# A ring of four state tiles instead of six in the selective-scan stage of a two-layer decoder

**Profile.** The page is one execution under the profiler, slowest core; times in us unless marked ns, Lnnn a source line. Parts: engine busy times, 40 slices in busy tenths (PEclk is TensorE's granted clock), DMA queues, the critical chain, the costliest instruction groups (busy, mean ns, idle before and its releaser), DMA issues.

```text
span 3058.8 us, 29404 instructions
## 1 busy us (share of the span) xinstructions
PE 2748.9 (90%) x8882; PEld 1503.4 (49%) x8882; DVE 1971.4 (64%) x3924; ACT 1104.2 (36%) x2014; POOL 641.3 (21%) x569
## 2 busy tenths in 40 slices
PE   6878888788848878799999999999999999899998
PEld 2333333333236644455544555455544555478886
DVE  3996987969974445668863878278845878223222
ACT  4435325344322312145532555145523554121111
POOL 0643534516401034511101111011101111000000
PEclk9998988989969989999999999999999999999999
DMA  3111111111131113110012000200011001400000
GB/s 116 55 48 56 63 42 63 69 42 49 35 110 55 46 44 129 57 40 15 15 37 74 14 18 16 81 25 18 15 47 64 14 18 37 159 28 28 28 14 14
DMA packets 67391, 145.10 MB, mean 47 GB/s; under 512 B 8115, under 2 KB 24755, under 8 KB 66230
## 3 DMA queue, kind: packets, MB, share of 16 engines
q1 hardware_dynamic: 56310, 106.15, 10.5%
q0 software_dynamic: 5472, 21.01, 1.8%
q10 hardware_dynamic: 5472, 16.32, 1.5%
HBM read 113.77 MB, written 29.69 MB: 47 GB/s over the span
## 4 chain that ended last, share of the span: by engine, by line
PE 62%; DVE 18%; issue 10%; POOL 5%; ACT 2%; DMA 1%; SPq 0%; DVEq 0%; POOLq 0%; ACTq 0%
PE bank L474 35%; PE bank L758 7%; POOL h L1465 3%; PE bank L713 3%; PE bank L772 3%; DVE h L1156 3%; PE bank L773 3%; PE bank L776 3%; DVE sm L1388 2%; DVE p L1399 1%; DVE val L1327 1%; PE bank L594 1%; PE bank L801 1%; PE bank L802 1%; PE bank L698 1%
## 5 line engine op out<-in xcount | busy, mean ns | idle before, releaser
L1465 POOL TENSOR_TENSOR h<-du,Bb 128x1024 f32<-128x1024 f32 x128 | 306.2, 2395 | 188.4 <-DVE h L1161 173.4
L1156 DVE TENSOR_TENSOR_SCAN h<-bank,h 128x512 f32<-128x512 f32 x256 | 297.8, 1203 | 22.7 <-POOL h L1465 15.1
L883 ACT ACTIVATE bank<-dt,A 128x512 f32<-128x512 f32 x256 | 176.1, 691 | 329.4 <-DVE h L1156 329.0
L1005 ACT ACTIVATE p<-bank,sm,rq 128x512 f32<-128x512 f32 x256 | 199.0, 777 | 208.0 <-DVE sm L1392 208.0
L474 PE MATMUL bank<-pT,v 128*128 128x512 f32 x512 | 237.7, 608 | 2.9 <-ACT pT L828 2.9
L191 POOL TENSOR_SCALAR rstd<-mv 128x1 f32<-128x1 f32 x96 | 28.3, 295 | 1002.7 <-DVE mv L185 1002.7
L474 PE MATMUL bank<-xT,wxq 128*128 128x512 f32 x512 | 230.6, 593 | 3.2 <-ACT xT L828 3.2
L758 PE MATMUL bank<-woh,oT 128*128 128x512 f32 x512 | 225.0, 601 | 9.4 <-DMA woh<-in_Wo 7.4
L1520 POOL TENSOR_TENSOR rq<-rq,mhalf 128x4 f32<-128x4 f32 x64 | 65.5, 1024 | 790.8 <-DVE rq L1379 790.8
L474 PE MATMUL bank<-kr,q 128*128 128x512 f32 x512 | 230.6, 593 | 0.0
L594 PE MATMUL bank<-h,ident 128*128 128x512 f32 x256 | 151.5, 675 | 87.3 <-DVE h L1161 86.9
(11 more groups left out here) (199 smaller groups left out, 5136.9 us busy)
## 6 DMA issues: line engine op xcount, KB each, us to landing
Bb<-bc_dram SPq DMA_DIRECT2D x32, 512.0 KB, 3.7
Cb<-bc_dram SPq DMA_DIRECT2D x32, 512.0 KB, 3.8
x_dram<-xo POOLq DMA_DIRECT2D x16, 1024.0 KB, 4.7
xc<-x_dram SPq DMA_DIRECT2D x16, 1024.0 KB, 5.3
woh<-in_Wo SPq DMA_DIRECT2D x64, 256.0 KB, 2.7
idx<-in_idx SPq DMA_DIRECT2D x64, 129.0 KB, 2.1
w_dram<-val SPq DMA_DIRECT2D x64, 129.0 KB, 2.5
xc<-in_x SPq DMA_DIRECT2D x4, 1024.0 KB, 7.3
```

What stands on the lines that cost most here:

```text
L883: act.activation(bank[2 + n][:, :], dt[:, et, :], ACT.Exp, scale=A[:, et, 2 * w + n:2 * w + n + 1]).then_inc(dA_ready, 1)
L1005: act.activation(p4[:, t, :], bank[4 + t][:, :], ACT.Exp, bias=sm4[:, 4 + t:5 + t], scale=rq[:, hh % 2, 1, t:t + 1], accum_out=sm4[:, 8 + ...
L1156: dve.tensor_tensor_scan(h[:, s, n, :], bank[2 + n][:, :], h[:, s, n, :], 0.0, ALU.mult, ALU.add).then_inc(scanned, 1)
L1465: pool.tensor_tensor(h[:, U % HR, :, :], du[:, et:et + 1, :].to_broadcast([P, 2, S]), Bb[:, w % 2, :, :], ALU.mult).then_inc(dBu_ready, 1)
```

**Old kernel.**

- time, median of 3 runs: 3056.57 us (3052.25 to 3060.51)
- the profiled execution's own time: 3060.51 us
- its span: 3058.8 us
- TensorE (PE) busy: 2748.9 us, 90%
- VectorE (DVE) busy: 1971.4 us, 64%
- ScalarE (ACT) busy: 1104.2 us, 36%
- GpSimd (POOL) busy: 641.3 us, 21%
- the scan stage: units from 76.7 us to about 845 us, four chunks

**Reference program.**

```python
x = _layernorm(x + _L0_attn_ref(x, ...))            # linear attention, 16 heads
x = _layernorm(x + _L0_xattn_ref(ctx_1024, x, ...)) # selective scan, gated by x
x = _layernorm(x + _L0_ffn_ref(x, ...))
x = _layernorm(x + _L1_attn_ref(x, ...))
x = _layernorm(x + _L1_xattn_ref(x, ctx_1024, ...))
x = _layernorm(x + _L1_ffn_ref(x, ...))

def _L0_xattn_ref(...):           # batch 4, length 512, 512 inner channels, 16 states
...
    def step(state, inp):
        d, b, c, u = inp
        dA = jnp.exp(d[..., None] * A)
        state = state * dA + (d * u)[..., None] * b[:, None, :]
        y = jnp.einsum('bdn,bn->bd', state, c)
        return (state, y)
    _, ys = jax.lax.scan(step, state0, (dt_t, B_t, C_t, u_t))
    y = jnp.moveaxis(ys, 0, 2)
    y = y + D[None, :, None] * x
    y = y * silu(z)
...
```

**Change tried.** The ring `h` has four slots of two states instead of six. GpSimd's input of unit U then waits for TensorE's addition of unit U-4 instead of U-6. The tiles that are allocated behind `h` move down by 8 KB per partition; nothing else is different.

```diff
--- before.py
+++ after.py
@@ -49,7 +49,7 @@
 UL = NIDX // UNITS // P
 HR5 = 3
 DN = ((0, 4), (4, 8), (8, KF1 - 1), (KF1 - 1, KF1))
-HR = 6
+HR = 4
 SBUF_END = 229344
 LN_EPS = 1e-5
 START = 1
```

**Effect.** New time over old: 1.0063, so slower.

With four slots the kernel takes 3074.82 us (median of 6 runs, 3070.09 to 3079.76), against 3054.91 us (6 runs) for the kernel before: a ratio of 1.0063, with a 95% interval of 1.0047 to 1.008. That is 20 us or 0.6% slower. The instructions and their order on every engine are the same.

What follows compares the result with a forecast made beforehand. TensorE was taken as latest in the first third of a chunk's scan, with VectorE and GpSimd setting the pace behind it. Waits of 2.5 plus collisions of 2.2, about 4.7 us a chunk, 19 us in four, gave 3075 us, range 3062 to 3090.

Steps and rivals of the forecast that it cites:

- two terms: In each chunk's scan: waits of about 2.5 us and collisions of 2.2 us, about 4.7 us a chunk, 19 us in four.
- 10 us of waits: VectorE's scans waiting for GpSimd inputs that TensorE releases late: about 2.5 us a chunk, 10 us in four.
- the collisions: GpSimd's inputs starting at any phase hold up products and key additions: one to three a chunk, 2 to 5 us net.
- TensorE is the latest engine in the first third of each chunk's scan: Six projections between its additions keep TensorE without a gap; unit 7 ends at 331.5 us, releasing GpSimd's input of unit 13.
- Input 11: Released by TensorE's unit 7, done at about 334.0, while scan 11 began at 330.86: 3.2 us late.
- The product of unit 0: VectorE's product started while GpSimd wrote its third input; 3.11 us, half again and more above the others.
- Later in a chunk there is no new cost, and no slack either: Later TensorE lags by two slots only at unit 26; nothing between the scan and the chunk's end has slack.
- input 30: Late in a chunk, TensorE lags by two slots at unit 26, where VectorE is slow enough for this input.
- The way to no slowdown: Old collisions, products held up by inputs 13 and 30, vanish and pay for new waits: about 3059 us; within 0.3% 0.14.

**Why the time came out as predicted though neither of its two terms did.**

The prediction was 3075 us, about 19 us slower, and the kernel takes 3074.82 us, 20 us or 0.6% slower than before. That the two agree so closely is luck: of the two terms of the sum, 10 us of waits did not occur, and the collisions, put at 2.2 us a chunk, cost 5.2 to 6.4 us. Which engine comes late, and that collisions follow from it, was foreseen. Below, an input is what GpSimd writes for a unit, and a product is VectorE's multiplication of the unit's states by C. The steps one by one:

- **TensorE is the latest engine in the first third of each chunk's scan, and its additions decide when slots come free.** Right. It executes six projections among the additions of the first eight units and has no gap there. With four slots in place of six GpSimd waited for TensorE's additions for 89.5 us at 30 places; before, it was 15.1 us at 4.
- **Late releases alone let VectorE wait about 2.5 us a chunk, 10 us in four.** This term was wrong. VectorE's scans waited for GpSimd for 15.1 us in both kernels, all of it for the first input of each chunk. The waits were worked out with VectorE at its old times, but collisions had delayed it by 9.2 us up to unit 10 in the second chunk, so every late input was there when its scan came. Input 11 was ready 49.0 us into that chunk, later than the 45.3 us at which scan 11 had begun before, but scan 11 now began at 52.3 us. The waits and the collisions use up the same slack and are not to be added. With four slots and one input of the product moved to PSUM, which removes the product's collisions, waits do appear, but only at unit 11 and of 1.1 to 1.6 us a chunk: 4.9 us in four.
- **Inputs that start at any phase hold up products and the additions of the keys.** Right in mechanism, and too small in number and size. I had one to three a chunk and 2.2 us net; in the second chunk five products (units 4, 5, 7, 8, 10) lost 2.0, 1.2, 2.1, 1.8 and 2.1 us. Only scan 11's old wait for ScalarE (2.1 us) and product 11's old collision (0.7 us) came back. Over the four chunks: products +26.6 us, additions of the keys +4.3 us, idle time of the scan -7.4 us. The product of unit 0, from which the collision was read, takes 3.11 us, which is not half again what an undisturbed one takes (1.23 us) but 2.5 times as much.
- **Later in a chunk there is no new cost, and no slack either.** Nearly right. Besides input 30, which was foreseen, GpSimd also waited for TensorE at inputs 14 and 22 of the second chunk, for 1.3 and 1.65 us. VectorE was 6.4 us late at unit 12 of that chunk and 6.4 us late at unit 31; between, product 20 lost 0.4 us, product 28's old collision of 0.8 us went, and product 29 lost 0.3 us more than before. The way to no slowdown, old collisions paying for new waits, gave back 0.7 us at unit 11 and 0.8 us at unit 28 and no more.

The main cause of the 20 us is the exclusion between GpSimd's input and VectorE's instructions with both inputs in SBUF, set off by TensorE's late releases. Three comparisons show it. With six slots but GpSimd's wait on TensorE set as for four, the kernel took 3073.82 us, so the wait is what costs. With three quarters of the work left out of the six projections that TensorE executes early in each chunk, so that it releases nearly in time, four slots took 3041.21 us and six 3039.08 us. With late releases but a product that reads one of its inputs from PSUM, the stage's four chunks were only 5.0 us longer with four slots than with six, where they had been 23.2 us longer with the product in SBUF.

The rows show the exclusion closely. In the second chunk GpSimd's input 10 began at 330.22 and took 2.35 us, to 332.57. The product of unit 8 began at 330.60 and is recorded with 3.06 us, to 333.66, which is 1.09 us behind the input's end. All 29 lengthened products of that trace, and the 16 of the kernel before, end 1.08 or 1.09 us behind the end of the input, wherever in it they began; an undisturbed product takes 1.23 us. So nearly all of a product's work comes after the input. The Trainium skill says, in "SBUF — State Buffer", section "Who interferes with whom", that a VectorE instruction with two SBUF inputs contends with a GpSimd instruction that reads SBUF, and that one with at most one such input (outside the two-port modes) does not; its section "Summary: rules for kernel authors" adds that the one that comes second is blocked fully until the first has finished. The runs agree: 1.23 us became 3.3 us with both inputs in SBUF, the half products that read PSUM stayed between 678 and 693 ns, and the scans, which read their decays from PSUM, kept 1203 ns on average, with four slots as with six.

One difference stays open. The three stretches between the chunks, in which no scan runs, took together 192 to 199 us in the eight traces, and everything behind the last chunk's scan 2205 to 2215 us, with no order by number of slots in either. In the profiled execution with four slots they were 4.6 and 9.0 us shorter than in the one with six. I can't say what sets them, nor whether they account for the 3 us by which the medians differ less than the chunks.

**What to carry to other kernels.**

A ring between a producer on GpSimd and a consumer on VectorE does more than cover delays: while it is deep enough, the producer is released by the consumer itself and runs in step with an instruction that doesn't mind it. With six slots 104 of GpSimd's 108 waits were ended by a product of VectorE; with four slots it was 71 of 101. When a slot is too few, a third engine's timing releases the producer at any phase. Before shrinking a ring, look at which engine ends the producer's waits with the new depth, and at what the other engine would be executing then; and don't add the waits to the collisions, since a delayed consumer hides a late input. Where the phase can't be kept, moving one input of the consumer to PSUM removes its collisions (3068.45 us in place of 3074.82 us here with four slots, though 3059.63 us in place of about 3055 us with six). The intervals of the first two overlap, but in the traces the four chunks are 13.2 us shorter together.

**What the runs showed of the hardware that was not expected.**

- Two inputs of GpSimd in direct succession cost a product the most. With four slots the input of 322.17 us began while the product before was still running (until 322.65 us), took 2.70 us in place of 2.35 us, and ended alongside the scan; the second began at 324.82 us, 0.11 us ahead of the next product, ran to 327.17 us, and the product ended at 328.25 us. So the product lost all but 0.3 us of an input's 2.35 us, and the exclusion holds in both directions.
- A scan that writes into the PSUM bank from which it reads takes 1216 ns, against 1203 ns when it writes to SBUF, and two half products from PSUM take 1.29 us against 1.23 us for the whole one from SBUF.
